# Graph attention with residual and layer norm: two more units in turn, values in eight-row pieces, s fetched at other chunks

## The diff under test

Units 4 and 5 are worked in turn like units 0 and 1, and what follows a unit's end (sums, head, exponential, adding to the residual) is moved to match. The values of heads 0 and 1 come in two pieces of eight tiles, in the order (0,0), (1,0), (0,1), (1,1) as (head, piece). One comparison of chunk 3 moves from ScalarE to VectorE and one of chunk 5 the other way. The fetches of s, of the second half's adjacency and of the residual stand at other chunks, and the second half's tiles are coded at a lower rate.

```diff
-ON_SCALAR = ((2, 4, 3, 4) + (4, 3, 4, 3) + (4, 4, 4, 3) + ...
+ON_SCALAR = ((2, 4, 3, 3) + (4, 4, 4, 3) + (4, 4, 4, 3) + ...
-        FIRST = ((0, CJ), (CJ, NJ))
+        FIRST = ((0, 2 * CJ), (2 * CJ, NJ))
         def piece_by(h, i, g):
-            return 4 * h + 2 * i + g + 1
+            return 4 * i + 2 * h + g + 1
         def wait_values(eng, h, c):
-            eng.wait_ge(lows_by_vector, piece_by(h, min(c, 1), 1) if h < 2 else values_by(h, 1))
+            eng.wait_ge(lows_by_vector, piece_by(h, c // 2, 1) if h < 2 else values_by(h, 1))
+        LATE_PAIR = H
+        LATE_END = NCH * (H + 2) - 1
         def place(m):
-            return FIRST_TWO[m] if m < 2 * NCH else (m // NCH, m % NCH)
+            v, b = m // NCH, m % NCH
+            if v // 2 == 0 or v // 2 == LATE_PAIR // 2:
+                u, c = FIRST_TWO[m % (2 * NCH)]
+                return 2 * (v // 2) + u, c
+            return v, b
...
# SyncE: load_s(u) and the adjacency tiles, by the chunk that each follows
-            s(3) 8, s(4) 11, s(5) 16, s(6) 20, s(7) 24; tiles NJ..NJ+15 at chunks 5 to 16
+            s(3) 8, s(4) 12, s(5) 14, s(6) 18, s(7) 21; tiles NJ..NJ+15 at chunks 5 to 18
...
# ScalarE, after signs(1)
-            piece_highs(0, 1, 0)
-            piece_highs(0, 1, 1)
-            signs(2, 0, 2)
-            keep_proj2(2)
-            keep_proj2(3)
-            piece_highs(1, 0, 0)
-            piece_highs(1, 0, 1)
-            signs(2, 2, CJ)
-            signs(3, 0, 2)
-            piece_highs(1, 1, 0)
-            piece_highs(1, 1, 1)
-            signs(3, 2, CJ)
+            piece_highs(1, 0, 0)
+            piece_highs(1, 0, 1)
+            keep_proj2(2)
+            signs(2, 0, 3)
+            keep_proj2(3)
+            signs(3, 0, 3)
+            piece_highs(0, 1, 0)
+            piece_highs(0, 1, 1)
             ...
             signs(4)
+            piece_highs(1, 1, 0)
+            piece_highs(1, 1, 1)
             signs(5)
             signs(6)
             head_highs(2, 0)
...
# VectorE, after neg_mask(0) and signs(1)
-            piece_scale(0, 1, 0)
-            piece_scale(0, 1, 1)
             code(5)
             code(6)
             code(7)
-            pos_mask(1)
-            piece_lows(0, 1, 0)
-            neg_mask(1)
-            piece_lows(0, 1, 1)
             piece_scale(1, 0, 0)
             piece_scale(1, 0, 1)
+            pos_mask(1)
+            neg_mask(1)
+            piece_lows(1, 0, 0)
+            piece_lows(1, 0, 1)
             ...
             signs(2)
-            piece_lows(1, 0, 0)
-            piece_lows(1, 0, 1)
             pos_mask(2)
             neg_mask(2)
-            piece_scale(1, 1, 0)
-            piece_scale(1, 1, 1)
-            piece_lows(1, 1, 0)
-            piece_lows(1, 1, 1)
+            signs(3)
+            piece_scale(0, 1, 0)
+            piece_scale(0, 1, 1)
             pos_mask(3)
             neg_mask(3)
+            piece_lows(0, 1, 0)
             for n in range(2 * CJ, 3 * CJ):
                 code(n)
             pos_mask(4)
+            piece_lows(0, 1, 1)
             neg_mask(4)
+            piece_scale(1, 1, 0)
+            piece_scale(1, 1, 1)
             signs(5)
             pos_mask(5)
             neg_mask(5)
+            piece_lows(1, 1, 0)
+            piece_lows(1, 1, 1)
             for n in range(3 * CJ, NJ):
                 code(n)
-            head_scale(2, 0)
             pos_mask(6)
             neg_mask(6)
+            head_scale(2, 0)
             head_scale(2, 1)
...
         def coded_by(m):
-                return NJ + (0, 1, 2, 3, 5, 7, 9, 11, 14, NJ)[min(max(c, 0), 9)]
+                return NJ + (0, 1, 2, 3, 4, 6, 7, 8, 10, 11, 12, 14, NJ)[min(max(c, 0), 12)]
# TensorE
-                if c < 2:
+                if c < 2 or u < 2:
                     wait_values(pe, u % H, c)
```

More of the change, by code:

```diff
@@ L18 @@
 NCORES = 8
-ON_SCALAR = ((2, 4, 3, 4) + (4, 3, 4, 3) + (4, 4, 4, 3) + (4, 4, 4, 4) + (4, 4, 4, 4) + (4, 3, 4, 3) * 3)
+ON_SCALAR = ((2, 4, 3, 3) + (4, 4, 4, 3) + (4, 4, 4, 3) + (4, 4, 4, 4) + (4, 4, 4, 4) + (4, 3, 4, 3) * 3)
 def gat_resnorm(nc, xT, x, adjT, w, a_src, a_dst, out):
@@ L307, in adj_tile @@
             return adj_in[:, b, :] if b < ARING else (spare_in if n < NJ else late_in)[:, b - ARING, :]
+        LATE_PAIR = H
+        LATE_END = NCH * (H + 2) - 1
         FIRST_TWO = ((0, 0), (0, 1), (1, 0), (1, 1), (0, 2), (1, 2), (0, 3), (1, 3))
         def place(m):
-            return FIRST_TWO[m] if m < 2 * NCH else (m // NCH, m % NCH)
+            v, b = m // NCH, m % NCH
[3 more added lines that the diff above has]
+            return v, b
         def last(u):
-            return 2 * NCH - 2 + u if u < 2 else NCH * u + NCH - 1
+            return NCH * (u + 2) - 2 if u in (0, LATE_PAIR) else NCH * u + NCH - 1
         def of_unit(u):
@@ L398, in _ @@
             sp.wait_ge(squares_made, H + NX)
[L399 to L402, removed]
+            in_chunk(5)
+            load_adj(NJ)
+            load_res(0, 0)
+            in_chunk(6)
+            load_adj(NJ + 1)
+            load_res(0, 1)
+            in_chunk(7)
+            load_adj(NJ + 2)
+            load_adj(NJ + 3)
             in_chunk(8)
             load_s(3)
+            load_res(0, 2)
+            in_chunk(9)
+            load_adj(NJ + 4)
             load_res(0, 3)
-            in_chunk(9)
-            load_adj(NJ + 3)
-            load_adj(NJ + 4)
             in_chunk(10)
@@ L412, in _ @@
             load_adj(NJ + 6)
+            load_adj(NJ + 7)
+            in_chunk(12)
             load_s(4)
-            in_chunk(12)
-            load_adj(NJ + 7)
             load_adj(NJ + 8)
@@ L418, in _ @@
             load_adj(NJ + 9)
+            in_chunk(14)
+            load_s(5)
             load_adj(NJ + 10)
-            in_chunk(14)
+            in_chunk(15)
             load_adj(NJ + 11)
+            in_chunk(16)
             load_adj(NJ + 12)
-            in_chunk(15)
+            in_chunk(17)
             load_adj(NJ + 13)
             load_adj(NJ + 14)
-            in_chunk(16)
+            in_chunk(18)
             load_adj(NJ + 15)
-            load_s(5)
-            in_chunk(18)
+            load_s(6)
+            in_chunk(19)
             load_res(1, 0)
             load_res(1, 1)
-            in_chunk(19)
+            in_chunk(20)
             load_res(1, 2)
             load_res(1, 3)
-            in_chunk(20)
-            load_s(6)
-            in_chunk(24)
+            in_chunk(21)
             load_s(7)
@@ L636, in _ @@
                     head_exp(0)
-                if c == 0 and u >= 3:
-                    head_exp(u - 2)
+                if m == LATE_END + 3:
+                    head_exp(LATE_PAIR)
+                elif m % NCH == 0 and m // NCH >= 3 and m // NCH != H + 2:
+                    head_exp(m // NCH - 2)
             head_exp(NU - 2)
@@ L913, in _ @@
                 pos_mask(m)
-                if c == 0 and u >= 3:
-                    add_exp(u - 2)
+                if m + 1 < M:
+                    signs(m + 1)
+                neg_mask(m)
+                v, b = divmod(m, NCH)
+                added = LATE_PAIR if m == LATE_END + 3 else v - 2 if b == 0 and v >= 3 and v != H + 2 else None
+                if added is not None:
+                    add_exp(added)
                 if m == 2 * NCH + 3:
                     add_exp(0)
-                if m + 1 < M:
-                    signs(m + 1)
                 if m == 2 * NCH:
@@ L923, in _ @@
                     add_head(0)
[L924 to L933, removed]
+                if added is not None:
+                    add_head(added)
+                if b == 3 and v != H + 1:
+                    make_head(v - 1)
+                if m == LATE_END + 2:
+                    make_head(LATE_PAIR)
+                ended = LATE_PAIR if m == LATE_END + 1 else v - 1 if b == 2 and v != H + 1 else None
+                if ended is not None:
+                    lift_sums(ended)
+                    join_sums(ended)
+                    make_recip(ended)
                 for n in range(coded_by(m - 1), coded_by(m)):
@@ L941, in _ @@
                         head_lows(u + 1, c - 2)
-                if u == H + 1 and c < 2:
+                if v == H + 1 and b < 2:
                     dve.wait_ge(elu_steps, 2 * H)
-                    for t in range(c * NI // 2, (c + 1) * NI // 2):
+                    for t in range(b * NI // 2, (b + 1) * NI // 2):
                         norm_stats(t)
-                if u == H + 1 and c == 2:
+                if v == H + 1 and b == 2:
                     dve.wait_ge(norm_steps, NI)
```

## The computation

```python
Wh = (X @ W).reshape(B, N, H, F)             # B 8, N 2048, H 4, F 64, float32
e = leaky_relu(e_src[:, :, None, :] + e_dst[:, None, :, :], 0.2)
e = jnp.where(A > 0, e, -1e9)
alpha = softmax(e, axis=2)
Hout = elu(einsum('bijh,bjhf->bihf', alpha, Wh))
out = layernorm(X + Hout.reshape(B, N, H * F))
```

## The kernel as it stood

| what | value |
| --- | --- |
| time, median of 3 runs | 195.62 us (193.94 to 196.55) |
| profiled execution's own time | 196.21 us |
| its span, slowest core (core 5) | 194.4 us |
| spans of the cores | 187.7 to 194.4 us |
| PE busy, of the span | 171.4 us, 88% |
| DVE busy | 155.4 us, 80% |
| ACT busy | 152.8 us, 79% |
| DMA | 27.63 MB, mean 142 GB/s |
| ACT comparison into sign, 128x1024 | x116, mean 1137 ns |
| ACT idle ahead of sign, until s_bc landed | 8.0 us, 3 times, longest 5.4 |
| ACT idle ahead of val_rows of head 2 and 3, until scaled | 2.7 us, once |
| DVE coding of an adjacency tile | mean 683 ns |
| DVE pos, neg | mean 1222, 692 ns |
| PE chunk of 128 matmuls in the chain, full clock | 4.26 us |

### One profiled run, no edit

The page is one execution under the profiler, slowest core; times in us unless marked ns, Lnnn a source line. Parts: engine busy times, 40 slices in busy tenths (PEclk is TensorE's granted clock), DMA queues, the critical chain, the costliest instruction groups (busy, mean ns, idle before and its releaser), DMA issues.

```text
span 194.4 us, 9295 instructions; the slowest of 8 cores (187.7 to 194.4 us)
## 1 busy us (share of the span) xinstructions
PE 171.4 (88%) x4275; PEld 159.6 (82%) x4275; DVE 155.4 (80%) x268; ACT 152.8 (79%) x189; POOL 23.8 (12%) x27
## 2 busy tenths in 40 slices
PE   6999998986799996996996889998999999959950
PEld 2298498876799996986996889998999999959940
DVE  0509689988988899799989959649999969599862
ACT  5068599788994999999999995399999889930160
POOL 2086200197000000000000000000050000000211
PEclk9999899999699999998899999999999999996995
DMA  4999737564268665993769887244200550000033
GB/s 91 292 295 339 228 115 142 185 200 159 84 171 171 204 158 143 146 209 122 216 134 220 217 270 178 82 128 116 89 3 3 157 177 7 3 3 5 3 108 108
DMA packets 10891, 27.63 MB, mean 142 GB/s; under 512 B 930, under 2 KB 5348, under 8 KB 10852
## 3 DMA queue, kind: packets, MB, share of 16 engines
q1 hardware_dynamic: 10852, 27.04, 49.9%
HBM read 24.91 MB, written 2.13 MB: 139 GB/s over the span
## 4 chain that ended last, share of the span: by engine, by line
PE 50%; ACT 24%; DVE 8%; DMA 8%; issue 6%; SPq 0%; POOLq 0%; POOL 0%; DVEq 0%
PE banks L1119 39%; ACT sign L536 20%; DMA s_bc<-s_rows 6%; PE banks L1066 4%; PE banks L1073 2%; ACT val_rows L557 2%; DVE pos L698 2%; PE banks L1136 2%; DVE neg L704 2%; DMA neg<-a_dst 1%; DVE scaled L711 1%; PE banks L1142 1%; DMA s_rows<-sT 1%; DVE scaled L725 1%; ACT val_rows L545 1%
## 5 line engine op out<-in xcount | busy, mean ns | idle before, releaser
L536 ACT ACTIVATE sign<-s_bc,small_d 128x1024 fp8e4<-128x1024 f32 x116 | 122.5, 1137 | 8.1 <-DMA s_bc<-s_rows 8.0
L1119 PE MATMUL banks<-val_rows,pos 128*128 128x65 f16 x2048 | 111.0, 196 | 13.9 <-DVE neg L704 8.7
L1119 PE MATMUL banks<-val_rows,neg 128*128 128x65 f16 x2048 | 110.1, 196 | 0.1
L1119 PEld LDWEIGHTS banks<-val_rows,pos 128*128 128x128 fp8e4 x2048 | 85.7, 99 | 16.3 <-issue 12.9
L1119 PEld LDWEIGHTS banks<-val_rows,neg 128*128 128x128 fp8e4 x2048 | 85.2, 100 | 0.2 <-issue 0.2
L698 DVE SCALAR_TENSOR_TENSOR pos<-sign,adj_code 128x1024 int32<-128x1024 int32 x32 | 39.1, 1222 | 12.3 <-issue 8.0
L668 DVE TENSOR_SCALAR adj_code<-adj_in 128x1024 uint8<-128x1024 int32 x24 | 16.1, 683 | 10.6 <-DMA adj_in<-adjT 10.6
L704 DVE TENSOR_SCALAR neg<-pos 128x1024 int32<-128x1024 int32 x32 | 22.2, 692 | 0.5
L454 POOL TENSOR_TENSOR rstd<-var_eps,minus_half 128x2 f32<-128x2 f32 (+2 forms) x4 | 5.0, 1252 | 138.6 <-DVE var_eps L899 138.6
L645 ACT ACTIVATE expo<-head 128x128 f32<-128x128 f32 (+1 forms) x3 | 1.0, 345 | 10.7 <-DVE head L983 10.7
L1066 PEld LDWEIGHTS banks<-w_aug,xT_sb 128*128 128x128 f32 x64 | 8.5, 211 | 0.7 <-DVE w_aug L788 0.7
(11 more groups left out here) (91 smaller groups left out, 126.7 us busy)
## 6 DMA issues: line engine op xcount, KB each, us to landing
adj_in<-adjT SPq DMA_DIRECT2D x24, 512.0 KB, 6.1
s_bc<-s_rows SPq DMA_DIRECT2D x7, 512.0 KB, 6.0
xT_sb<-xT SPq DMA_DIRECT2D x2, 1024.0 KB, 9.0
adj_code<-adjT SPq DMA_DIRECT2D x4, 512.0 KB, 6.4
xT_sb<-x SPq DMA_DIRECT2D x8, 256.0 KB, 4.4
wh<-adjT SPq DMA_DIRECT2D x4, 512.0 KB, 6.1
out<-xT_sb SPq DMA_DIRECT2D x6, 256.0 KB, 4.2
out<-xT_sb SPq DMA_DIRECT2D x1, 512.0 KB, 2.9
```

What stands on the lines that cost most here:

```text
L536: a = act.activation(sign[:, m % SRING, i, :].bitcast(F8), s_bc[:, u % SBR, :], ACT.Prelu, bias=small_d[:, h, CJ * c + i:CJ * c + i + 1], ...
L1119: i = pe.matmul(slot_of(u, it, g), mask[:, m % RING, k, it * P:(it + 1) * P].bitcast(F8), val_rows[:, u % H, g, j, lo:lo + C], start=opens ...
```

## Measured

The kernel now needs 2.6% more time.

The changed kernel takes 200.2 us (median of 4 runs, 199.47 to 200.84) where the kernel before takes 194.99 us (4 runs, 193.94 to 196.55): 1.026 times the time before, with a 95% interval of 1.017 to 1.035. The sum had said 193.0 us.

A forecast was written before the change was run, and what follows sets the result against it. TensorE was taken to set the end, fed by ScalarE's comparisons. From 195.6 us, front +3.3, middle -1.5 and -0.5, end -3.9 gave 193.0 us, range 189.3 to 197.0.

The forecast's parts named there:

- The sum: Whole kernel: 195.6 us plus 3.3 for the front, minus 1.5 and 0.5 (middle) and 3.9 (end), giving 193.0 us.
- the two waits of ScalarE: Before chunk 8: ScalarE idles 3.5 us before copies of piece (1,1), some 4.5 us before head 2's copies (before 2.7).
- What the front costs: Up to chunk 8: chunk 5 at the old time, chunk 8 some 3.3 us later.
- the early gain: Chunks 2 and 3 start sooner without pieces they don't need; about 4 us gained by chunk 4.
- the subtraction that chunk 5 needs: Front: chunk 5 now also needs the subtractions of piece (1,1); no separate size given.
- What the end gives: Near 175 us: fetching s for unit 7 sooner removes 2.2 us TensorE idle and about 1.7 us low clock.
- What the middle gives: TensorE holes near 105 to 116 us: half credited, 1.5 us; the one at 132: 0.5 us.

The follow-up runs named there:

- the late part alone: Kernel after with the front of the kernel before; late units in turn, fetches and coding rate stay changed: 0.994 times before (0.985 to 1.004).

## Review

### Why the prediction was wrong

**The main cause.** The change reorders the work ahead of chunk 8 so that ScalarE, which makes the comparisons for every chunk, stands still twice for products of VectorE: 3.7 us ahead of the copies of head 1's second piece and 4.7 us ahead of the copy of head 2, on all eight cores. The masks of chunk 8 come 4.8 us later (78.6 for 73.9 us, median core). With this front alone in the old kernel the time is 1.025 times before (1.012 to 1.038); with the old front in the new kernel, 0.994 (0.985 to 1.004). VectorE gets its comparisons late, makes the last subtraction of head 1's values late, and TensorE stands for that subtraction ahead of chunk 5 (5.1 us on six cores, 4.1 and 3.6 on two; none before). With only ScalarE's comparisons put ahead of those copies (three of chunk 5's four, and chunk 7's), no work changed, ScalarE's two waits fall to 2.1 us, TensorE's to 0.7 to 1.7, and the time to 1.0035 (0.998 to 1.009). So it is the order on ScalarE and the idle time it makes; the larger pieces, the pairing and the transfers, all still there in that run, cost nothing that it could measure.

**That the two waits of ScalarE would arise: right.** The first was put at 3.5 us and is 3.69; the second at 4.5 and is 4.68. By the Trainium skill, "Trainium Architecture — The Big Picture", section "Inside one NeuronCore", each engine has its own instruction stream and they meet only through semaphores. The trace agrees: comparisons that needed nothing stood behind a copy whose input was missing.

**What the front costs, put at 3.3 us: too small.** The sum had 4 us won by chunk 4, chunk 5 at its old time, and 3.3 us lost by chunk 8. It is 4.8 us to chunk 8 in the median core, between 3.4 and 7.4 on the eight cores against before's median, and 1.025 times before for the front alone, which is 4.9 us of 195 (2.3 to 7.4). In the median core TensorE starts chunk 4 2.6 us sooner (52.2 for 54.8) and chunk 5 2.3 us later (61.2 for 58.9). So the early gain was real but smaller, and the subtraction that chunk 5 needs, which was named without a cost, held TensorE for 5.1 us. At 50 us TensorE had done some 80 matmuls more than before in the median core, 2.7 us of its work, and at 75 us some 100 fewer, 3.3 us behind.

**What the end gives, put at 3.9 us: the step that failed.** It was said that s for unit 7, asked for sooner, would leave the path, and that TensorE's 2.2 us of idle time and 1.7 us of low clock near 175 us would go with it. The fetch did leave the path. But ScalarE's wait for it was 1.4 us on the slowest core before, and 1.0 to 2.6 on the eight. Most of that core's wait for s stood ahead of chunk 20, for unit 5. ScalarE's timeline before, core 5, the first comparisons of units 5 and 7:

```profile
124.73 4.27 ACT L536 ACTIVATE sign<-s_bc,small_d 128x1024 fp8e4<-128x1024 f32 x4 [5.39 <-DMA s_bc<-s_rows]
156.36 4.27 ACT L536 ACTIVATE sign<-s_bc,small_d 128x1024 fp8e4<-128x1024 f32 x4 [1.36 <-DMA s_bc<-s_rows]
```

And the new order of the late units took more than the wait gave. With the waits for s of units 6 and 7 taken off, the masks of chunks 20 to 31 need 41.0 us before, within 0.1 us on all eight cores; after, with no such wait, they need 44.3 us, and more on two cores. So the stretch grew by 1.2 us although 2.1 us of waiting (median core) had gone from it. Nor did TensorE's idle time go: ahead of and within chunk 29, where those 2.2 us stood, it is 1.5 us in the median core before and 2.0 after.

In ScalarE's waits the exchange looks like this. Its wait for s went from 4.4 to 8.0 us in total to 0 to 1.4, and its wait for the heads of finished units rose from 2.9 us to 6.3 to 9.1. Together they were 8.1 us in the median core and are 7.1. With units 4 and 5 in turn both end at chunks 22 and 23, VectorE's program takes up their sums at the masks of chunks 24 and 26, and the last mask ends 28.6 to 28.7 us after it took up the first, in six kernels on eight cores each. Putting ScalarE's exponential one chunk later only moved the wait to the next one (4.4 us) and brought no time. That VectorE's row of sums, heads and masks there sets this distance is read from its timeline; no run took it apart.

**Two misreadings led there.** The end was sized on TensorE's idle time and clock on the slowest core, not on the wait that was to be removed, which was 1.4 us. And the low clock of 170 to 180 us, put at 1.7 us, was that of this core and of one other (0.83 on both, 1.00 on the other six). From the last mask to the end these two take 19.4 us before and the other six 18.2 to 18.3, so 1.1 us was lost on two cores and nothing on six. After, that stretch takes 19.5 us on every core. Half a microsecond of the 1.2 is only that the last neg now stands ahead of the head of unit 6; from the start of the last pos to the end it is 21.5 us for 20.75, so 0.7 us is a loss.

**What the middle gives, put at 2.0 us: the number came out, for another reason.** It was credited to TensorE's stops within chunks near 105 to 116 us and one at 132. The masks of chunks 8 to 20 do take 52.4 us in place of 54.5. But before, they take 53.0 us on every core plus the wait for s of unit 5 (0.6 to 5.4 us, 1.5 in the median core), whatever TensorE's stops within chunks were (0.7 to 2.9 us in sum over chunks 11 to 20). After, that wait is gone and the rest is 52.4. So the number was luck, and the stops stayed: they sum to 3.2 us on the slowest core after, for 2.9 before.

Nor was the gain kept. With the late part alone chunks 20 to 31 take 46.4 us in place of 43.1: 44.3 is the least that any core shows, and the masks, which run ahead, stop where VectorE waits up to 3.9 us for TensorE to finish unit 4. Most cores of that run held a lower clock (0.82) than those before, so the size of that wait is not the order's alone. Of the 5.9 us credited to middle and end together, the late part alone shows 1.1 (0.994 of 195 us; from 2.9 gained to 0.8 lost).

**The sum.** With what the runs give for the two halves, +4.9 for the front alone and -1.1 for the late part alone, it would have been 195 + 3.8 = 198.8 us; measured 200.2. The sign hung on a gain at the end for which a successor to the removed wait was never looked for.

### What to carry to other kernels

Before an in-order engine that feeds the bottleneck, ask of each instruction what it waits for, and put work that waits for nothing ahead of it; here a few lines of ScalarE's order were worth 2 per cent, with no work changed. When a wait is to be removed, find what the engine would wait for next before crediting it, and size it on the median core, not on the slowest. Judge a schedule by one milestone on all cores (here the masks of chunk 8): with ScalarE's first wait mended alone it came at 74.3 to 76.1 us on the eight cores, against 77.3 to 81.3 us after, where the two run times could not be told apart.

### What the runs showed of the hardware

On the chips of the experiments many cores held a granted clock of 0.81 through whole stages, where the first chip gave 1.00. Windows of the kernel with the new late part and the old front, core 0, and of the kernel after, core 7 (stretch, length, busy and count of PE, PEld, DVE, ACT, POOL; clock, DMA share, GB/s):

```profile
150.00:170.00 20.00, 20.00 (x589) 19.97 (x586) 17.45 (x26) 18.72 (x19) 0.00 (x0) 0.81 0.10 31
```

```profile
155.00:170.00 15.00, 15.00 (x471) 15.00 (x469) 14.58 (x22) 13.73 (x15) 0.00 (x0) 1.00 0.12 40
```

Both are fully busy: 589 / 20 = 29.5 matmuls per us at 0.81 and 471 / 15 = 31.4 at 1.00. A clock lower by 19% makes these matmuls of 65 columns, each with its own weight load, only 6% slower. The Trainium skill, "TensorE: Matmul & The Clock Gate", part 1, has a peak-current limit that takes a whole die to 13/16 of the clock, 0.8125, once three of its cores run dense matmuls. The level agrees with the rows. The reach does not: in the profiled run of the late part alone cores 4 and 5 show means of 0.965 and 0.978 beside 0.822 and 0.817 of cores 6 and 7 of the same die. The clock went by pairs of cores (0 and 1, 2 and 3, 4 and 5, 6 and 7). In 67 executions on the two chips of the experiments all 268 pairs were of one kind, both cores at 0.81 to 0.84 or both at 0.935 and more, while 69 of the 134 dies held a pair of either kind. And on the first chip, with the same work on all eight cores, no core's mean was under 0.94. So the measurement decides that part.

TensorE also stops in the midst of chunks, with their masks and values long there. The longest such stop on the slowest core is 1.60 us before, and after, in the chain of waits (start us, us, what), 3.23 us:

```profile
97.66 9.67 PE banks L1136 x295
107.33 3.23 issue
110.56 9.53 PE banks L1136 x217
```

Both come 295 matmuls into unit 3's row of chunks, so neither hangs on a chunk's semaphores. It is no accident of one core: seven of the eight cores before stop at that very matmul (0.35 to 1.60 us) and five after (0.64 to 3.23 us), and before, further stops of 0.3 to 1.7 us come on various cores 127, 253, 380 and 508 matmuls behind it. On the slowest core after, VectorE then waits 2.8 us for the sums of unit 4, where six of the others do not wait. What holds TensorE there was not tried.
